# Pair loops written out in full, two subtractions of VectorE one tick earlier, and the output product one tick later

**Profile.** One profiled execution on the slowest core, in us unless ns is written; L12 is line 12 of the kernel. 1 busy time (PEld: TensorE's weight loads), 2 busy tenths in 40 slices (PEclk: granted clock), 3 DMA queues, 4 the chain that ended last, 5 costly groups with the idle time before them and its releaser, 6 DMA issues.

```text
span 1527.3 us, 42128 instructions
## 1 busy us (share of the span) xinstructions
PE 1433.8 (94%) x16346; PEld 1085.4 (71%) x16346; DVE 1076.0 (70%) x1559; ACT 1087.6 (71%) x1196; POOL 1147.4 (75%) x589
## 2 busy tenths in 40 slices
PE   6797989998999999998999899989999999999988
PEld 2543668776778777776777777868777778777755
DVE  5753977776778777877777777767777778776333
ACT  1243678877787768776877687768877787778954
POOL 2334679887888778877888698869887888788755
PEclk9799999999999999999999999999999999999999
DMA  3000230202011020202020202020202011020000
GB/s 93 0 1 2 50 81 12 63 12 48 25 37 38 22 55 14 61 9 65 14 61 12 65 9 66 9 65 13 62 12 47 27 35 40 18 56 25 2 1 28
DMA packets 30829, 51.74 MB, mean 34 GB/s; under 512 B 8112, under 2 KB 14768, under 8 KB 30640
## 3 DMA queue, kind: packets, MB, share of 16 engines
q1 hardware_dynamic: 28272, 47.69, 12.5%
q10 hardware_dynamic: 2368, 1.32, 0.3%
HBM read 5.67 MB, written 1.05 MB: 4 GB/s over the span
## 4 chain that ended last, share of the span: by engine, by line
PE 74%; DVE 13%; issue 7%; POOL 4%; DMA 1%; ACT 1%; DVEq 0%; SPq 0%; ACTq 0%; POOLq 0%
PE ps L561 15%; PE ps L575 13%; PE ps L576 13%; PE ps L588 7%; PE ps L590 7%; PE ps L592 6%; DVE maxes L971 4%; DVE q L965 3%; DVE k L964 3%; POOL p_lo L1116 2%; PE ps L568 2%; PE ps L462 2%; PE ps L464 2%; PE ps L463 2%; PE ps L438 1%
## 5 line engine op out<-in xcount | busy, mean ns | idle before, releaser
L1116 POOL TENSOR_TENSOR p_lo<-p,p_hi 128x1024 f16<-128x1024 f32 x472 | 1019.2, 2164 | 231.4 <-ACT p_hi L786 222.2
L971 DVE TENSOR_REDUCE maxes<-ps 128x1 f32<-128x512 f32 x1024 | 694.2, 689 | 186.2 <-PE ps L561 177.3
L782 ACT ACTIVATE p<-ps 128x1024 f32<-128x1024 f32 x512 | 528.6, 1032 | 271.3 <-PE ps L576 246.3
L786 ACT ACTIVATE p_hi<-ps 128x1024 f16<-128x1024 f32 x512 | 526.5, 1028 | 0.0
L588 PEld LDWEIGHTS ps<-v_head,p_hi 128*128 128x128 f16 x4096 | 373.6, 96 | 132.3 <-issue 104.3
L561 PE MATMUL ps<-k 128*128 128x512 f32 x1024 | 423.4, 417 | 21.1 <-issue 18.0
L588 PE MATMUL ps<-v_head,p_hi 128*128 128x65 f16 x4096 | 433.7, 194 | 3.2 <-POOL p_lo L1116 2.2
L590 PE MATMUL ps<-v_head,p_hi 128*128 128x64 f16 x4096 | 430.5, 195 | 0.0
L575 PE MATMUL ps<-q,k 128*128 128x512 f32 x1024 | 428.5, 418 | 1.9 <-ACT p L771 1.9
L592 PE MATMUL ps<-v_head,p_lo 128*128 128x65 f16 x4096 | 427.8, 192 | 0.0
L576 PE MATMUL ps<-q,k 128*128 128x512 f32 x1024 | 404.1, 395 | 0.0
(11 more groups left out here) (129 smaller groups left out, 934.6 us busy)
## 6 DMA issues: line engine op xcount, KB each, us to landing
q<-k SPq DMA_DIRECT2D x64, 256.0 KB, 3.6
v_head<-v_all SPq DMA_DIRECT2D x16, 516.0 KB, 3.3
k<-k SPq DMA_DIRECT2D x64, 128.0 KB, 2.2
k<-q SPq DMA_DIRECT2D x64, 128.0 KB, 2.2
xT_sb<-in_xT SPq DMA_DIRECT2D x4, 256.0 KB, 6.9
wkq<-in_wkq SPq DMA_DIRECT2D x16, 64.0 KB, 1.9
out_xT<-xT_sb SPq DMA_DIRECT2D x4, 256.0 KB, 2.1
v_all<-in_wgu SPq DMA_DIRECT2D x2, 384.0 KB, 5.7
```

Of the source, the lines that this page charges most:

```text
L782: nc.scalar.activation(p32[:, p % RING, :], src, ACT.Exp, scale=DH ** -0.5)
L786: nc.scalar.activation(p_hi[:, p % RING, :], src, ACT.Exp, scale=DH ** -0.5).then_inc(hi_done, 1)
L971: ins = nc.vector.tensor_reduce(maxes[:, t, kb:kb + 1], src, AX, ALU.max).then_inc(aux_used, 1)
L1116: nc.gpsimd.tensor_tensor(p_lo[:, p % RING, :], p32[:, p % RING, :], p_hi[:, p % RING, :], ALU.subtract).then_inc(lo_pool, 1)
```

**Old kernel.**

- time, median of 3 runs: 1530.99 us (1528.0 to 1531.45)
- the profiled execution: its time, its span: 1529.1 us, 1527.3 us
- TensorE matmul busy: 1433.8 us, 94% of the span
- GpSimd, ScalarE, VectorE busy: 75%, 71%, 70% of the span
- mean granted TensorE clock: 0.981 of full speed
- instruction queues q8 and q14: 2.36 MB and 0.37 MB in 189 packets

**Reference program.**

```python
def _L0_attn_b_ref(x, W_w, W_b, out_w, out_b):
    qkv = x @ W_w.T + W_b
    Q, K, V = jnp.split(qkv, 3, axis=-1)
    ...
    dots = jnp.einsum('bhik,bhjk->bhij', q, k) * scale
    attn = jax.nn.softmax(dots, axis=-1)
    out = jnp.einsum('bhij,bhjk->bhik', attn, v)
    ...
    return out @ out_w.T + out_b
```

**Change tried.** The loops over pairs become loops of the program's text, so that each of the seven pairs is written out with constant wait counts. VectorE's two low parts are those of ticks 29 and 30 of a head, in place of 29 and 31. The "out" job comes two ticks behind its "turn", in place of one; the written-out head of the program grows from six ticks to seven to hold it. Caching of the helper functions only affects the building of the program.

```diff
-ROT = 6
+ROT = 7
...
-LOW_DVE = (29, 31)
+LOW_DVE = (29, 30)
...
         if p % PAIR == (HEAD + 8 * b + 12) % PAIR:
             jobs.append(("turn", b))
-        if p % PAIR == (HEAD + 8 * b + 13) % PAIR:
+        if p % PAIR == (HEAD + 8 * b + 14) % PAIR:
             jobs.append(("out", b))
...
-            earlier = aux_jobs(p - 1, last) + aux_jobs(p, last)[:k]
+            earlier = aux_jobs(p - 2, last) + aux_jobs(p - 1, last) + aux_jobs(p, last)[:k]
             return earlier[::-1].index(("turn", aux_jobs(p, last)[k][1]))
...
-            with pe.Fori(0, NP - 1) as g:
+            for g in range(NP - 1):
                 for p in range(ROT, ROT + PAIR):
                     tick(g, p, False)
...
-                dve.wait_ge(dve_step, steps["n"] if steps["g"] is None else steps["g"] * steps["per"] + steps["n"])
+                dve.wait_ge(dve_step, steps["n"])
```

More of the change, by code:

```diff
@@ L22 @@
 import math
+from functools import cache
 from contextlib import ExitStack
@@ L57 @@
 DOWN_BANK = (0, 1, 0, 3)
-LOW_DVE = (29, 31)
+LOW_DVE = (29, 30)
 AUX_BANKS = (5, 6, 7)
+@cache
 def head_jobs(p, last):
@@ L419, in pair_moves @@
                 load_wo(g + 1)
-            with sp.Fori(0, NP - 1) as g:
+            for g in range(NP - 1):
                 pair_moves(g, False)
@@ L790, in _ @@
                 tick(0, p, False, first=True)
-            with act.Fori(0, NP - 1) as g:
+            for g in range(NP - 1):
                 for p in range(ROT, ROT + PAIR):
@@ L802, in _ @@
         def _(dve):
-            steps = {"n": 0, "g": None, "per": 0}
+            steps = {"n": 0}
             def step_wait(k):
                 steps["n"] += k
-                dve.wait_ge(dve_step, steps["n"] if steps["g"] is None else steps["g"] * steps["per"] + steps["n"])
+                dve.wait_ge(dve_step, steps["n"])
             def link(ins):
@@ L1030, in _ @@
                 tick(0, p, False, first=True)
-            steps["per"] = 8 + 8 + 2
-            with dve.Fori(0, NP - 1) as g:
-                steps["g"], before = g, steps["n"]
+            for g in range(NP - 1):
                 for p in range(ROT, ROT + PAIR):
                     tick(g, p, False)
-                assert steps["n"] - before == steps["per"], steps["n"] - before
-            steps["g"], steps["n"] = None, before + (NP - 1) * steps["per"]
             for p in range(ROT, ROT + PAIR):
@@ L1122, in _ @@
                 tick(0, p, False, first=True)
-            with pool.Fori(0, NP - 1) as g:
+            for g in range(NP - 1):
                 for p in range(ROT, ROT + PAIR):
```

**Effect.** The kernel now needs 3.4% less time.

The changed kernel takes 1481.2 us (median, 1478.32 to 1481.73 us) against 1531.22 us before (a fourth run counted beside the three of the table): a ratio of 0.9664 with a 95% interval of 0.963 to 0.9698. The profiled execution took 1481.73 us, with a span of 1479.8 us, 47.5 us less than the span before.

The account below looks back on a forecast made before the run. TensorE, busy for 94% of the span, was taken as the bound. Savings of 18 + 9 + 6 = 33 us, less 3 us kept back for new waits, gave 1531 - 30 = 1501 us, range 1491 to 1513 us.

Parts of the forecast that it names:

- the three pieces of idle time: TensorE's own idle time at loop ends, at waits for q and at waits for the turned block: 18 + 9 + 6 us.
- the loops: At the back edges of the loop over seven pairs, TensorE idles with nothing to wait for; writing pairs out saves 18 us.
- the output product: TensorE waits 6.7 us for the turned block, eight times 0.8 us; one further tick hides that, saving 6 us.
- 3 us were kept back for new waits: At the head's end, ScalarE and GpSimd have less slack without the gaps, so 3 us is held back from the saving.
- the six listed gaps: TensorE stands idle six times for about 3 us at the loop's back edges, 18.0 us in all.
- constant wait counts save nothing more: In the written-out pairs, constant wait counts bring no saving beyond the loop's gap of 3.33 us.
- the comparison of two pairs: Neighbouring marker stretches, 160.91 us with a gap and 157.55 us without; their difference was taken as the gap itself.
- written-out code costs nothing by itself: Read from the stretch of 157.55 us ending in the last, written-out pair: written-out code adds no time.
- The low part of tick 31: VectorE makes it in the next head's first tick, delaying q by 11.2 us; a tick earlier, about 9 us comes back.
- the place between two projections: VectorE's 1906 ns subtraction between a head's first and second projection makes projections keep their banks too long, so TensorE waits.
- The strongest rival: Gaps are instruction fetch; three in each of seven pairs cost 63 us for 33 saved, near 1561 us; chance of slower 0.03.

**Why the prediction was wrong.**

The direction was right, and each of the three pieces of idle time brought something. The sum was too small, 30 us against 50 us, because each term was read from TensorE's list of waits, and a stall or a gap can cost more than its row lists. By the profiled spans, which fell by 47.5 us, the loops brought 22.7 us where 18 us were predicted, the low parts 16.2 us where 9 us were, the output product 6.7 us where 6 us were; 3 us were kept back for new waits, which never came. By the medians the loops were missed by most: 31 us. (Lengths of a pair below are distances between one operation of VectorE, neg_max, and the same one a pair later.)

- **Main cause of the gain: the loops, written out.** The prediction took 18 us, the six listed gaps, and said that constant wait counts save nothing more. With the loops written out and nothing else changed, the kernel took 1503.02 us against 1534.06 us beside it; in the profiled executions that is 22.7 us of the 47.5 us by which the span fell. Of these, 18.0 us are the gaps. About 3.6 us come from pairs without a gap, which take 157.03 us in place of 157.55 us, over seven pairs: among others a wait for neg_max that came in every pair now comes once. That constant wait counts do this was not shown apart from the rest of the written-out form. The last 1.4 us were lost to the clock: behind the first gap TensorE ran at a granted clock of 0.56, and that pair took 4.4 us longer for a gap of 2.9 us. With the loops put back alone the clock was 0.50 or 0.72 behind five of the six gaps, and of the 35 us lost the gaps were 24.3 us and the slow stretches 10.7 us. The medians give 31 us for the loops written out alone; why 8 us more than the spans stays open, as those other executions of the kernel before have no trace.
- **The failed step on the loop** was the comparison of two pairs, 160.91 us with a gap and 157.55 us for the next, which ends in the last, written-out pair. The markers lie near tick 28, and the loop ends at tick 69, so of the second stretch 41 of 64 ticks ran in the loop too, both heads' boundaries among them. It could show the gap, and did, but not the loop's other costs; and its gap of 3.33 us was one of the five behind which the clock stayed at 1.00. That written-out code costs nothing by itself was not contradicted: the instruction queue q8 moved 2.10 MB in 128 packets after and 2.36 MB in 144 before.
- **The low part of tick 31 was mis-sized, the largest miss by the spans**: 9 us predicted, 16.3 us measured when it was put back alone. It stands for TensorE's wait for q behind a subtraction of VectorE; the row lists 11.2 us, and the prediction took less than it, where more was due. It left out the next row of the same cause (1.3 us, the transpose behind the stalled projection), and a stalled matmul costs more than its listed idle time: back to back, matmuls of 512 columns start 0.23 us apart though each is drawn 0.39 us long, and the listed idle time only begins where the drawn one ends. One stalled projection started 1.12 us behind the matmul ahead of it, for a listed wait of 0.73 us, and the matmul behind it followed after 0.34 us. By the length of a pair the two stalls cost 2.4 us, by the rows 1.8 us.
- **Its mechanism was half right.** The prediction blamed the place between two projections, and used the mean of 1906 ns. That mean hid two cases: 1.23 us alone, 2.94 us where GpSimd's subtraction ran at the same time. With GpSimd held back until VectorE was done, and the subtraction left in its old place, the kernel took 1481.05 us, the same as with the whole change. The Trainium skill's page "SBUF — State Buffer", section "SBUF: two separate sides", says that a VectorE operation with two SBUF inputs and a GpSimd operation that reads SBUF take a shared pair of ports by turns, and that the one that starts second waits for the whole of the other. The trace agrees: VectorE's subtraction, begun 0.28 us behind GpSimd's, ended 1.08 us behind its end.
- **The output product**: 6 us predicted, 7.7 us by the medians and 6.7 us by the spans when it was put back alone. A pair then takes 1.0 us more, for a listed wait of 0.77 us.
- **The 3 us kept back for new waits never came.** TensorE has no new wait of any size, and every pair takes 153.5 us.
- **The strongest rival**, instruction fetch that a longer program pays several times a pair, is not seen: no idle time for issue is left in TensorE's list of waits. What fills the loop's gap itself was not shown.

The profiled spans add up: 22.7 us for the loops (1527.3 to 1504.6 us), and from there to 1479.8 us another 24.8 us for the low parts and the output product, of which putting them back one at a time shows 16.2 and 6.7 us; about 2 us go to both together or to scatter. The medians of the kernel before differ by more than that from one set of runs to another, 1527.08 to 1534.06 us.

**What to carry to other kernels.**

Size a stall by the distance between two equal markers with and without it, and not by the waiting engine's idle row; and check that the stretch taken as the one "without" really runs the other code from end to end. Where a group's mean lies far above its shortest instruction, look for an overlap with another engine before blaming the order of the work. An engine that a loop's back edge leaves idle may come back at half its clock, so look at the granted clock just behind each gap, where the engine counts as busy.

**What the runs showed of the hardware.**

- The gap at a loop's end, with nothing to wait for, was 2.9 to 3.3 us before, and 3.3 to 4.9 us in the kernel that had only the loops put back. What made it longer there was not found.
- The granted clock behind such a gap did not follow the gap's length alone: in the kernel before it stayed at 1.00 after one of 3.33 us and fell to 0.56 after one of 2.87 us, and in the kernel that had only the low parts moved it fell to 0.50 after one of 3.31 us and stayed at 1.00 after one of 3.13 us.
- Two subtractions of 128x1024 elements from SBUF, one on VectorE and one on GpSimd, do not run side by side: VectorE's took 1.23 us alone and 2.94 us when begun 0.28 us behind GpSimd's.
